# Two maxima instead of one in front of VectorE's first scan operation of an attention step

## The edit

VectorE's loop over the steps calls `tile()`, which takes the next maximum if the step has one left, twice instead of once before `slot_passed`. The remaining tiles are still taken one after each scan operation, and what is then left at the end of the step.

```diff
                         def tile():
                             if tiles:
                                 row_max(b, g + 1, tiles.pop(0))
 
                         tile()
+                        tile()
                         slot_passed(slot_of(b, g * STEPS + s), tile)
                         while tiles:
                             tile()
```

## The computation

```
# scan, for each channel, forwards and in reverse
a = a * decay + exp(k) * v          # numerator
b = b * decay + exp(k)              # denominator
out = sigmoid(r) * num / max(den, 1e-8) * gate

# attention, for each batch and head
scores = q @ k.T / sqrt(32)
attn = softmax(scores, axis=-1)     # needs the maximum of each row of scores
std = (attn @ v) @ Wo
```

## Baseline

| | before |
|---|---|
| median of 3 runs | 808.03 us |
| the profiled execution's own time | 809.21 us |
| its span | 807.5 us |
| TensorE (PE) matmuls busy | 681.7 us, 84% of the span |
| VectorE (DVE) busy | 590.4 us, 73% |
| ScalarE (ACT) busy | 424.8 us, 53% |
| GpSimd (POOL) busy | 91.0 us, 11% |
| VectorE's 256 maxima | 169.8 us, 684 ns each |
| granted TensorE clock, mean | 0.952 |

### Profiler output for the unedited kernel

The page is one execution under the profiler, slowest core; times in us unless marked ns, Lnnn a source line. Parts: engine busy times, 40 slices in busy tenths (PEclk is TensorE's granted clock), DMA queues, the critical chain, the costliest instruction groups (busy, mean ns, idle before and its releaser), DMA issues. The chain is left out here.

```text
span 807.5 us, 8646 instructions
## 1 busy us (share of the span) xinstructions
PE 681.7 (84%) x2970; PEld 295.6 (37%) x2970; DVE 590.4 (73%) x846; ACT 424.8 (53%) x611; POOL 91.0 (11%) x75
## 2 busy tenths in 40 slices
PE   2448869888988988889998997799998997899996
PEld 1224433233333345333333344333333354333344
DVE  3878777876857578987867678978858678856623
ACT  4446354545545453774655454765655454544643
POOL 3142111100000020310000020320000010100000
PEclk9979989789989999899999999899999999899999
DMA  9410340204031320240331320240321320133011
GB/s 256 150 52 27 78 117 14 67 26 105 27 79 27 85 73 15 66 103 27 79 98 34 79 78 14 67 104 14 79 68 38 79 65 1 53 79 80 1 40 52
DMA packets 64475, 52.39 MB, mean 65 GB/s; under 512 B 8240, under 2 KB 49456, under 8 KB 64432
## 3 DMA queue, kind: packets, MB, share of 16 engines
q1 hardware_dynamic: 53728, 47.37, 22.8%
q10 hardware_dynamic: 10704, 4.47, 2.2%
HBM read 22.33 MB, written 4.19 MB: 33 GB/s over the span
## 5 line engine op out<-in xcount | busy, mean ns | idle before, releaser
L1429 DVE TENSOR_REDUCE maxima<-scratch 128x1 f32<-128x512 f32 x256 | 169.8, 684 | 78.0 <-PE scratch L684 74.1
L1112 ACT ACTIVATE probs<-unit 128x1024 f32<-128x1024 f32 x128 | 130.3, 1021 | 146.8 <-PE unit L701 131.0
L684 PE MATMUL scratch<-stack 96*128 96x512 f32 x256 | 130.0, 534 | 27.5 <-DVE maxima L1429 21.7
L717 PE MATMUL mix_v<-probs,v_sb 128*32 128x512 f32 x512 | 143.3, 641 | 10.2 <-ACT probs L1112 9.3
L720 PE MATMUL mix_s<-probs,sum_w 128*32 128x512 f32 x512 | 143.3, 641 | 0.0
L560 POOL TENSOR_TENSOR num<-num,kt_sb 128x512 f32<-128x512 f32 x32 | 51.0, 1594 | 606.1 <-DVE num L1292 606.1
L701 PE MATMUL unit<-stack 97*128 97x512 f32 x256 | 104.6, 494 | 7.5 <-ACT v_sb L1052 4.7
L684 PEld LDWEIGHTS scratch<-stack 96*128 96x128 f32 x256 | 48.2, 190 | 132.0 <-DVE maxima L1429 74.7
L701 PEld LDWEIGHTS unit<-stack 97*128 97x128 f32 x256 | 45.3, 199 | 69.3 <-issue 50.9
L633 PE MATMUL unit<-wv_sb,h_all 128*128 128x512 f32 x128 | 66.0, 614 | 0.0
L621 PE MATMUL unit<-h_all,wq_sb 128*128 128x512 f32 x104 | 58.3, 643 | 4.5 <-DVE ratio L1383 2.4
(11 more groups left out here) (191 smaller groups left out, 1010.7 us busy)
## 6 DMA issues: line engine op xcount, KB each, us to landing
stack<-parts SPq DMA_DIRECT2D x192, 128.0 KB, 2.4
f_in<-in_fside_BxSxS SPq DMA_DIRECT2D x32, 256.0 KB, 3.0
x_in<-in_x SPq DMA_DIRECT2D x16, 256.0 KB, 3.9
x_res<-in_x SPq DMA_DIRECT2D x16, 256.0 KB, 2.9
out<-x ACTq DMA_DIRECT2D x16, 256.0 KB, 2.4
wq_sb<-in_L_attn_Wq SPq DMA_DIRECT2D x1, 1024.0 KB, 6.2
wk_sb<-in_L_attn_Wk SPq DMA_DIRECT2D x1, 1024.0 KB, 8.2
ratio<-in_L_ffn_weight SPq DMA_DIRECT2D x1, 1024.0 KB, 9.3
```

Of the source, the lines that this page charges most:

```text
L684: nc.tensor.matmul(dst[:], head[:, 0, P * t:P * t + P], head[:, 1, :], start=True, stop=True).then_inc(full, 1)
L717: nc.tensor.matmul(mix_v[64 * pr + D * j:64 * pr + D * j + D, :], v_sb[:, t, D * h:D * h + D], probs[:, slot(g, s), j, :], start=(t == 0), ...
L1112: nc.scalar.activation(probs[:, slot(g, s)], use.mem[:], ACT.Exp, scale=SCALE).then_inc(use.free, 1)
L1429: nc.vector.tensor_reduce(maxima[:, g % 2, i:i + 1], use.mem[:], AX.X, ALU.max).then_inc(use.free, 1)
```

## A guess before measuring

The prediction took TensorE, at 84% of the whole span, to bound the attention steps. Savings of 1 to 2 us, less some 0.5 us for late scans, gave 807.0 us, between 804.5 and 810.0.

## Timing with the edit

The kernel now needs 1.1% more time.

The changed kernel took 819.68 us (median of four runs, 818.16 to 821.39) where the kernel before took 808.25 us (four runs): ratio 1.0109, 95% interval 1.0065 to 1.0153. It is slower by about 9 us, outside the forecast range. Measured again later beside other runs of before it came to 1.0107 (1.0073 to 1.0141). The ratios here are estimates from all runs on both sides, given on record with their intervals; the quotient of the two medians can differ from them (1.0141 in this first measurement, with only four runs on each side, and 1.0107 in the later one).

What follows compares the result with a forecast made beforehand.

Steps and rivals of the forecast that it cites:

- 1 to 2 us saved: In VectorE's step loop: 0.1 to 0.2 us net in each of 13 groups of steps with an additional tile.
- late scans: In the attention steps: scans come 0.68 us later behind the moved maximum, costing some 0.5 us in all.
- TensorE bounds these steps: Inside the attention steps: TensorE bounds at 84% of the whole span; VectorE is nearly as full but seldom last.
- steps with two early tiles: Attention steps with both tiles waiting: nothing idles, only the scan comes 0.68 us later, for which ScalarE has slack.
- 13 groups of steps: Groups of steps with an additional tile, each taken to save 0.1 to 0.2 us on net.
- the step with the late second tile: Second tile written after the projection: fourth matmul gains about 0.3 us, next step's first matmul loses about as much.
- the strongest way to a slower time: Eleven or so late-tile steps: VectorE idles about 1 us each, a quarter reaching TensorE where VectorE is later; about 810.5 us.
- The 0.3 us that the fourth matmul was to gain: In the late-tile step: the second maximum ends near 360.1, so the fourth matmul gains about 0.3 us.

## Looking back

### Why the prediction was wrong

The changed order makes VectorE take two score maxima ahead of a step's first scan operation. The forecast was 807.0 us, 1 to 2 us saved, less 0.5 us for late scans, in a range of 804.5 to 810.0; the kernel took 819.68 us, 1.09% more than before.

**The main cause.** Six of the 61 steps with score tiles make it slower: steps 22 and 27 of the 32 of a batch, in each of the first three batches. There TensorE writes the step's second tile only behind the projection, VectorE waits for it, and the scan (1.22 us), which used to run in that gap, now runs behind the second maximum and holds up the third, for which TensorE stands still: 1.89 us instead of 0.77 at step 22. With the change in these steps alone the kernel took 821.82 us beside 812.65, ratio 1.0133; with the change everywhere but in the twelve steps in which TensorE turns scan inputs (these six among them, all with a late second tile) 809.28 us beside 812.65, ratio 0.9932. With all three maxima ahead of the scan in the same six steps VectorE idled as long for the late tile (1.25 us at step 22), TensorE's wait was 0.77 us again, and the ratio was 0.9988.

**That TensorE bounds these steps and the work stays the same** was right: VectorE's busy time is 590.3 us against 590.4, and what the order changed is when TensorE waits.

**That in steps with two early tiles nothing idles and the net is a gain** was right: with the change in these steps alone VectorE's idle time for tiles is 74.8 us against 74.1. The gain was under-sized: put at 1 to 2 us over 13 groups of steps (there are 12), less 0.5 us for late scans, measured as 0.68% of 812.65, 5.5 us (interval 0.29% to 1.06%). What the late scans cost for themselves no run shows. One source of the gain is that the fourth matmul of such a step no longer waits for a maximum behind the scan (step 18 of the first batch: a wait of 0.35 us went), but over the whole profile TensorE's score matmuls wait only 1.1 us less for maxima, so most of the gain isn't explained.

**That the step with the late second tile comes out about even** was about right for the step it was read from, 10, and this is the step of the argument that failed: it was taken to stand for all of them. The forecast had the idle time of about 1 us, and even named it as the strongest way to a slower time, but let only a quarter of it reach TensorE in each of eleven steps. Step 10 has four tiles and three scan operations with a maximum after each; of TensorE's three waits there one stayed, one grew by 0.51 us and one shrank by 0.30 us (0.55, 0.83 and 0.64 us against 0.55, 0.32 and 0.94 before). The 0.3 us that the fourth matmul was to gain didn't come: the second maximum had been held up by its tile and not by the scan. So that the step came out nearly even is luck in part: the gain that was counted on is missing, and one at the third wait wasn't foreseen. Steps 22 and 27 have three tiles and one scan operation: before, the second and third maximum came back to back behind the scan, and the third ended the wait. Putting the scan between them delays the third by about the time that VectorE stands idle ahead of the scan: 1.25 us at step 22, of which 1.12 us reached TensorE, and 0.40 us at step 27, where a wait of 0.70 us nearly went and one of 0.18 us became 1.31 us, 0.5 us more. Over the three batches that makes 4.9 us.

**The granted clock was left out.** In the trace of the changed kernel TensorE spent 92.6 us at half clock, before 79.8 us. Directly behind step 22's longer wait in the second batch it fell to 0.57 of full over 4 us, and TensorE lost another 1.65 us (3.92 less 2.27 us) there. Over all executions measured the mean clock is 0.944 for the changed kernel and 0.952 for the one before, and the mean spans 819.1 and 810.1 us. A straight-line fit over all kernels (95 executions), each kernel with an offset of its own, gives 0.34 us of span for each us at half clock. The share of time at half clock follows from the mean clock as twice what this lacks to 1: 91.9 us against 77.8. That puts what goes with the clock at 4.8 of the 9 us, an estimate. That the waits bring the falls is supported but not shown. Of nine places with the 1.89 us wait, in three traces, seven had a granted clock of 0.57 to 0.63 in the 4 us behind; of twelve with 0.77 us, in four traces, one had. With three extra matmuls in the wait, which cut it to 0.84 us, the clock fell in one place of three, but the kernel took 818.48 us (ratio 1.0083, 1.0055 to 1.0111), not told apart from the change itself. The Trainium skill, on its page "TensorE: Matmul & The Clock Gate", section "A second HAM failure mode: psum-queue depth-cycling", reports another kernel whose TensorE, idling briefly but often between groups of matmuls as it cycled through PSUM banks, kept changing between the two clock levels. The trace agrees in that brief idling was followed by the lower level: 4 us of which TensorE was busy 1.57 at a granted clock of 1.00, then 4 us at 0.57.

The terms don't close: 4.9 us of waits and 4.8 us with the clock, less 5.5 us gained in the other steps, are 4.2 us, and about 9 us were measured. The rest stays open; the ratios of the parts do add up, within wide intervals (-0.68% outside the twelve steps, +1.33% for steps 22 and 27 and +0.20% for steps 1, 5 and 10, against +1.09%).

### What to carry to other kernels

When one engine interleaves two streams, ask for each place whether the operand of the moved instruction is already there (here, whether the tile is written that the next maximum reads). Moving it ahead of independent work is good when it is; when it is not, the independent work loses its gap and lands in front of the next thing that someone waits for. So read each kind of step (when its operands are written, how many follow), not one specimen, and follow the consumer that needs the last item of the step. An in-order queue is what makes this bite: the Trainium skill, "PSUM — Partial Sum Buffer", section "Engine vs sequencer instructions", says that VectorE's queue is strictly first in, first out, and the traces agree, as the ready scan stood 1.25 us behind a maximum without its tile.

### What the runs showed of the hardware that was not expected

The granted clock spreads between executions of one and the same kernel, and the time with it: the kernel before ran at a mean clock of 0.944 with a span of 814.0 to 815.0 us and at 0.960 with 804.5 to 805.5 us. A change of ordering of one per cent or less is therefore only seen against runs of before on the same chip at the same time: beside the first run of the change the kernel before had a median of 808.25 us, beside the later ones 812.65 and 812.56 us.
